# The last layer of a fused transformer kernel, worked through batch by batch

**Profiler page.** The page is one execution under the profiler, slowest core; times in us unless marked ns, Lnnn a source line. Parts: engine busy times, 40 slices in busy tenths (PEclk is TensorE's granted clock), DMA queues, the critical chain, the costliest instruction groups (busy, mean ns, idle before and its releaser), DMA issues.

```text
span 695.8 us, 8286 instructions
## 1 busy us (share of the span) xinstructions
PE 535.0 (77%) x2697; PEld 325.5 (47%) x2697; DVE 450.1 (65%) x931; ACT 307.0 (44%) x438; POOL 284.8 (41%) x654
## 2 busy tenths in 40 slices
PE   4689899999769856332259964789999984899997
PEld 4355445454335534221144744445555433576566
DVE  6484888887081799999883556688888825410013
ACT  2434677776546421012425222357676763513321
POOL 4787858878878788788202000311111100000000
PEclk9798999999999955555568967899999999799999
DMA  8000030000040100000070000000000000000001
GB/s 243 16 7 23 12 118 5 6 5 4 5 154 4 48 2 2 2 1 1 17 257 1 1 0 0 1 0 1 1 0 1 1 1 0 1 1 0 1 0 35
DMA packets 16857, 17.06 MB, mean 25 GB/s; under 512 B 12000, under 2 KB 14800, under 8 KB 16336
## 3 DMA queue, kind: packets, MB, share of 16 engines
q10 hardware_dynamic: 3552, 9.76, 4.4%
q1 hardware_dynamic: 13264, 6.78, 3.7%
HBM read 14.84 MB, written 0.59 MB: 22 GB/s over the span
## 4 chain that ended last, share of the span: by engine, by line
PE 61%; DVE 24%; ACT 7%; issue 5%; DMA 2%; ACTq 1%; DVEq 0%
PE psum L543 9%; PE psum L531 9%; PE psum L567 9%; PE psum L585 8%; PE psum L515 7%; PE psum L356 5%; PE psum L598 4%; DVE nmx L1056 4%; DVE ws L1093 3%; ACT ws L1359 2%; DVE ws L1129 2%; DVE oT L1110 2%; DVE tmp L1135 2%; PE psum L477 1%; DMA ws<-in_skew_tail 1%
## 5 line engine op out<-in xcount | busy, mean ns | idle before, releaser
L1056 DVE TENSOR_REDUCE nmx<-psum 128x1 f32<-128x512 f32 x256 | 173.7, 689 | 44.0 <-PE psum L543 41.7
L1359 ACT ACTIVATE ws<-psum 128x1024 f32<-128x1024 f32 x128 | 130.2, 1023 | 57.3 <-PE psum L515 55.6
L543 PE MATMUL psum<-km,q 128*128 128x512 f32 x256 | 114.3, 456 | 15.2 <-DVE nmx L1056 9.4
L543 PEld LDWEIGHTS psum<-km,q 128*128 128x128 f32 x256 | 49.5, 196 | 85.3 <-DVE nmx L1056 59.2
L515 PE MATMUL psum<-q,km 128*128 128x512 f32 x256 | 81.6, 403 | 5.6 <-DVE xe L1020 4.4
L1501 POOL TENSOR_SCALAR km<-k_tmp,neg_lo 128x512 fp32r<-128x512 f32 x16 | 25.1, 1567 | 134.4 <-DVE k_tmp L1036 133.7
L531 PE MATMUL psum<-ws 128*32 128x512 f32 x512 | 68.2, 604 | 9.0 <-ACT ws L1359 6.6
L356 PE MATMUL psum<-tB,WB 96*128 96x512 f32 (+1 forms) x92 | 71.9, 781 | 0.0
L567 PE MATMUL psum<-tA,WA 128*128 128x512 f32 (+1 forms) x120 | 66.3, 635 | 7.2 <-ACT G L1472 4.6
L1472 ACT ACTIVATE G<-psum 128x512 f32<-128x512 f32 (+1 forms) x60 | 35.6, 596 | 69.6 <-PE psum L356 69.6
L1513 POOL TENSOR_TENSOR inv<-prow,power 64x3 f32<-64x3 f32 x63 | 55.4, 879 | 17.7 <-DMA prow<-gv 13.2
(11 more groups left out here) (230 smaller groups left out, 880.0 us busy)
## 6 DMA issues: line engine op xcount, KB each, us to landing
ws<-in_skew_w ACTq DMA_DIRECT2D x1, 2048.0 KB, 8.1
WA<-in_wa SPq DMA_DIRECT2D x1, 1818.0 KB, 12.6
G<-in_ada ACTq DMA_DIRECT2D x3, 592.0 KB, 5.6
W<-in_w SPq DMA_DIRECT2D x1, 1440.0 KB, 16.2
ws<-in_wb SPq DMA_DIRECT2D x1, 1363.5 KB, 8.8
WA<-in_wa ACTq DMA_DIRECT2D x1, 952.0 KB, 7.5
W<-in_w ACTq DMA_DIRECT2D x2, 360.0 KB, 9.3
W<-in_wb ACTq DMA_DIRECT2D x1, 714.0 KB, 5.3
```

Source lines behind the costliest of these rows:

```text
L543: pe.matmul(o, q1[:, i % 2, qt * 128:(qt + 1) * 128], km[:, i % 3, c, :], start=True, stop=True).then_inc(filled[k], 1)
L1056: dve.tensor_reduce(nmx[:, g % 2, part * 4 + c:part * 4 + c + 1], o, AX.X, ALU.max, negate=True).then_inc(empty(job), 1)
L1359: act.activation(Pb[:, buf], psum[:, 2 * pr:2 * pr + 2, :], ACT.Exp, scale=float(D) ** -0.5).then_inc(empty(job), 1)
```

**Starting point.**

| what | value |
|---|---|
| time, median of 3 runs | 703.18 us (699.21 to 706.31) |
| the profiled execution | 697.56 us |
| its span | 695.8 us |
| TensorE (PE) busy | 535.0 us, 77% of the span |
| VectorE (DVE) busy | 450.1 us, 65% |
| ScalarE (ACT) busy | 307.0 us, 44% |
| GpSimd (POOL) busy | 284.8 us, 41% |
| mean granted TensorE clock | 0.875 |

**Task.**

```python
h = _modulate(_ln(x), sh_msa, sc_msa)
qkv = (h @ w_qkv + b_qkv).reshape(B, N, 3, nh, hd).transpose(2, 0, 3, 1, 4)
q, k, v = (qkv[0], qkv[1], qkv[2])
attn = jax.nn.softmax(jnp.einsum('bhqd,bhkd->bhqk', q, k) * hd ** (-0.5), axis=-1)
o = jnp.einsum('bhqk,bhkd->bhqd', attn, v).transpose(0, 2, 1, 3).reshape(B, N, C)
o = o @ w_proj + b_proj
x = x + g_msa[:, None, :] * o
xn = _modulate(_ln(x), sh_mlp, sc_mlp)
xf = xn.reshape(-1, C)
gate_logits = xf @ w_gate
topk_logits, topk_idx = jax.lax.top_k(gate_logits, TOP_K)
gates = jax.nn.softmax(topk_logits, axis=-1)
cw = jnp.sum(jax.nn.one_hot(topk_idx, NUM_EXPERTS, dtype=xf.dtype) * gates[..., None], axis=1)
hmid = jax.nn.gelu(jnp.einsum('tc,ech->eth', xf, w1) + b1[:, None, :], approximate=True)
eo = jnp.einsum('eth,ehc->etc', hmid, w2) + b2[:, None, :]
moe = jnp.einsum('te,etc->tc', cw, eo).reshape(B, N, C)
return x + g_mlp[:, None, :] * moe
```

**Change tried.** In the last layer, batch 0's transposes, projection, residual, norm, second transposes and logits are issued within the attention's last steps. The experts run in the order of batches (all four for batch 0, then all four for batch 1); batch 1's projection, norm and logits are issued between the first four hidden stages. The back stage of a job follows the hidden stage of the next one. The inverse roots of the last layer's norms, and the exponentials of the router, become powers on GpSimd. The statistics of the last layer's first norm are issued between the additions of the rotation. The diff, cut to its core:

```diff
+EXPERT_JOBS = [(e, b) for b in range(B) for e in range(E)]
@@ attention_mm, TensorE @@
+                        elif n == NL - 1 and u == UNITS - 3:
+                            feature_rows(s + 1, 0, 7)
+                        elif n == NL - 1 and u == UNITS - 2:
+                            feature_tails(s + 1, 0, 7)
...
+                    if n == NL - 1 and u == UNITS:
+                        pe.wait_ge(wb_done, 4 + LOW_PIECES)
+                        for pair in range(2):
+                            projection(n, s + 1, pair)
+                    if n == NL - 1 and u == UNITS + 3:
+                        feature_rows(s + 2, 0, 4)
+                        feature_tails(s + 2, 0, 5)
+                    if n == NL - 1 and u == UNITS + 6:
+                        logits(s + 2, 0, 4)
@@ behind attention_mm in the last layer, TensorE @@
+                    for k, (e, b) in enumerate(EXPERT_JOBS):
+                        hidden(n, e, b, s + 2)
+                        if k == 0:
+                            feature_rows(s + 1, 1, 6)
+                            feature_tails(s + 1, 1, 7)
+                        if k == 1:
+                            for pair in (2, 3):
+                                projection(n, s + 1, pair)
+                        if k == 2:
+                            feature_rows(s + 2, 1, 6)
+                            feature_tails(s + 2, 1, 7)
+                        if k == 3:
+                            logits(s + 2, 1, 1)
+                        if k:
+                            back(n, *EXPERT_JOBS[k - 1], (k - 1) % 2)
+                    back(n, *EXPERT_JOBS[last], last % 2)
@@ attention, VectorE @@
+                    if n == NL - 1:
+                        if u == UNITS - 3:
+                            main_rows(s + 1, n, None, 0)
+                        if u == UNITS - 1:
+                            tail_rests(s + 1, 0)
+                        if u == UNITS:
+                            residual(("proj", n), n, 0, 0)
+                            statistics(0)
+                        if u == UNITS + 2:
+                            normalise(0, by_pool=True)
+                        if u == UNITS + 3:
+                            mains(s + 2, n, 2, [0])
@@ behind the attention of the last layer, VectorE @@
+                    choose(0)
+                    mains(s + 1, n, None, [1])
+                    weigh(0)
+                    residual(("proj", n), n, 0, 1)
+                    statistics(1)
+                    normalise(1, by_pool=True)
+                    combine(*EXPERT_JOBS[0])
+                    mains(s + 2, n, 2, [1])
+                    combine(*EXPERT_JOBS[1])
+                    choose(1)
+                    combine(*EXPERT_JOBS[2])
+                    weigh(1)
+                    for e, b in EXPERT_JOBS[3:]:
+                        combine(e, b)
                 if n == 1:
                     for pair in range(T // 2):
...
+                        if pair % 2:
+                            evacuated(dve, job)
+                            statistics(pair // 2)
@@ attention and experts, ScalarE @@
+                    if n == NL - 1:
+                        if u == UNITS - 2:
+                            tails(s + 1, n, None, [0])
+                        if u == UNITS + 3:
+                            tails(s + 2, n, 2, [0])
...
+                    if n == NL - 1 and k in (0, 2):
+                        tails(s + 1 + k // 2, n, (None, 2)[k // 2], [1])
@@ GpSimd @@
+            def norm_roots(half, norm):
+                span = slice(4 * half, 4 * half + 4)
+                pool.wait_ge(var_done, norm)
+                signal(pool.tensor_tensor(rstd[:, span], vare[:, span], power[:, span], ALU.pow), rstd_pool)
+
+            def router_powers(half):
+                span = slice(4 * half, 4 * half + 4)
+                pool.wait_ge(lg_ready, half + 1)
+                signal(pool.tensor_tensor(cnt[:, 1, span], power[:, T + 3:T + 4].unsqueeze(2).broadcast_to([128, 4, E]),
+                                          cw[:, span], ALU.pow), lg_exp)
...
+            for half in range(B):
+                norm_roots(half, 4 * B + half + 1)
             attention(NL - 1)
+            for half in range(B):
+                norm_roots(half, 5 * B + half + 1)
+                router_powers(half)
```

More of the change, by code:

```diff
@@ L190, in build @@
         dev = sb("dev", [128, T])
-        power = sb("power", [128, T + 3])
+        power = sb("power", [128, T + 4])
         sgn = sb("sgn", [128, ROT])
@@ L262, in build @@
         xe_nat = sem("xe_nat")
-        xe_dup = sem("xe_dup")
-        tB_done = sem("tB_done")
+        xe_dup = [sem(f"features{b}_in") for b in range(B)]
+        tB_done = [sem(f"tails{b}_done") for b in range(B)]
         hi_done = sem("hi_done")
@@ L335, in in_order, with tail_scratch @@
             return ap.rearrange("p (a u v) -> p a u v", u=4, v=4) if s == 3 else ap
+        def tail_scratch(s, half):
+            return k_tmp[32:64, :] if s > 7 and half == 0 else tBf[32:64, half * L:(half + 1) * L]
         def head_block(b, u, hh):
@@ L469, in subspace_map, with feature_rows, feature_tails @@
                     pe.matmul(o[0:96, C:2 * C], UTx[rows, 128:224], RU[rows, :], start=True, stop=True).then_inc(filled[4], 1)
+            def feature_rows(s, half, k):
+                pe.wait_ge(xe_dup[half], s + 1)
+                o = claim(("tA", s, half), k)
+                for j in range(4):
+                    last = pe.transpose(o[:, j * 128:(j + 1) * 128], xe[:, 4 * half + j, 0:128], ident[:])
+                last.then_inc(filled[k], 1)
+            def feature_tails(s, half, k):
+                o = claim(("tB", s, half), k)
+                for j in range(4):
+                    last = pe.transpose(o[0:96, j * 128:(j + 1) * 128], xe[:, 4 * half + j, 128:224], ident[:])
+                last.then_inc(filled[k], 1)
             def to_features(s, halves=range(2)):
                 for half in halves:
[L474 to L482, removed]
+                    feature_rows(s, half, 2 * half)
+                    feature_tails(s, half, 2 * half + 1)
             gram()
@@ L493, in ready, with pair_mm, projection, logits @@
                 evacuated(pe, ("tA", s, half))
[L494 to L507, removed]
+                pe.wait_ge(tB_done[half], s + 1)
+            def pair_mm(name, s, pair, k, wa, wb):
+                ready(s, pair // 2)
+                o = claim((*name, pair), k)
+                for j in range(2):
+                    tok = slice((2 * pair + j) * 128, (2 * pair + j + 1) * 128)
+                    pe.matmul(o[:, j * C:(j + 1) * C], tA[:, tok], wa, start=True, stop=False)
+                    last = tail_mm(o[:, j * C:(j + 1) * C], tB[:, tok], wb)
+                last.then_inc(filled[k], 1)
+            def projection(n, s, pair):
+                pair_mm(("proj", n), s, pair, 4 + pair, WAs[n][:, PC:PC + C], WBs[n][:, PC:PC + C])
+            def logits(s, half, k):
+                n = NL - 1
+                ready(s, half)
+                o = claim(("logits", half), k)
+                for j in range(4):
+                    tok = slice((4 * half + j) * 128, (4 * half + j + 1) * 128)
+                    pe.matmul(o[:, j * E:(j + 1) * E], tA[:, tok], WAs[n][:, GC:GC + E], start=True, stop=False)
+                    last = tail_mm(o[:, j * E:(j + 1) * E], tB[:, tok], WBs[n][:, GC:GC + E])
+                last.then_inc(filled[k], 1)
             def st_mm(n, i, kb, half):
@@ L572, in hidden, with back @@
                         mid(m)
-            def back(n, e, b):
+            def back(n, e, b, buf):
                 for m in range(1, 5):
@@ L584, in back @@
                             w += m == 4
[L585 removed]
+                            last = pe.matmul(o[:, j * C:(j + 1) * C], G[0:w, buf, m, tok], W2s[n][0:w, e, m, :],
                                              start=(m == 0), stop=(m == 4))
@@ L681, in _ @@
                     attention_mm(n, s)
[L682 to L690, removed]
-                if n == NL - 1:
[L692 to L698, removed]
@@ L699, in _ @@
-                if n < 2:
+                if n == NL - 1:
+                    pe.wait_ge(w2_in[n], 16)
+                    last = len(EXPERT_JOBS) - 1
+                    for k, (e, b) in enumerate(EXPERT_JOBS):
[14 more added lines that the diff above has]
+                    back(n, *EXPERT_JOBS[last], last % 2)
+                else:
+                    to_features(s + 1)
+                    if n == 0:
+                        pe.wait_ge(rest_in, 16)
+                        pe.wait_ge(wb_done, 2)
+                    for pair in range(T // 2):
+                        projection(n, s + 1, pair)
+                    if n == 0:
+                        generators(0)
+                    to_features(s + 2)
@@ L700, in _ @@
                     pe.wait_ge(ones_set, n + 1)
-                pe.wait_ge(w2_in[n], 16)
```

(138 more changed lines are left out.)

49 lines of the change are left out of this document (13 added, 36 removed).

**Effect.** Run time went down by 3.1%.

The changed kernel takes 681.98 us (median of four runs, 679.77 to 682.41) against 703.51 us before in the same comparison (699.21 to 706.31). The ratio is 0.9693 with a 95% interval of 0.9639 to 0.9747: faster by 3.1%, between 17.8 and 25.4 us. TensorE is busy for as long as before (535.0 us before, 535.5 after), now 79% of the span and not 77%: it waits less.

A forecast was written before the change was run, and what follows sets the result against it. The prediction took the kernel to be bound, where the change acts, by a chain across engines, not by one engine. Its terms summed to minus 17.3 us, giving 686 us, with a range of 680 to 695.

The forecast's parts named there:

- Start of the first expert: Last layer's drain and gap: batch 0's chain moves into the drain, lengthening it 3.5 us; first expert near 583, minus 17.6 us.
- the low clock: First expert's products after the gap: they no longer meet TensorE's lowered granted clock, minus 1.7 us.
- Batch 1's work among the experts: Last layer's experts: batch 1's half of the gap's TensorE work comes back there, plus 5.3 us.
- bank waits: Among the experts, where batch 1's work comes back: waits for banks, plus 1.5 us.
- The waits at each second hidden stage: Experts: four waits of 0.77 us for the activation's bank go, as another job's back stage stands between, minus 3 us.
- The attention's start: Last layer's first norm: square root, four small VectorE steps and part of the statistics leave the path, minus 1.8 us.
- The way to a slower end: Drain's eight steps stretched from 2.9 to 6 us, batch 1's work waiting as before: about 708 us; slower, chance 0.04.

**Why the prediction was right.**

The prediction was 686 us with a range of 680 to 695; 681.98 us was measured. Its mechanism, that batch 0's chain leaves the path when it runs within the attention's drain (its last eight steps, which have no maxima), is the main cause: in the traces it makes 16.5 of the 19.1 us that the last layer gained. With batch 0's transposes, projection, norm and logits put back behind the attention, and everything else of the change kept, the kernel took 700.87 us, which is no faster than before (ratio 0.9994, 0.9964 to 1.0025). Splitting the batches alone puts 5.3 us of batch 1's work among the experts, where TensorE is the limit, and shortens the gap, from the attention's last transposes to the first expert product, by 3.5 us only, because one batch's chain of waits is nearly as long as that of two.

- Start of the first expert, forecast 17.6 us earlier. In the traces the gap shrank by 21.24 us (21.73 to 0.49) and the drain grew by 2.92 us where 3.5 was estimated: 18.3 us. The step held.
- What the gap was made of. The prediction called it a chain across engines and charged the low clock 1.7 us, in the first expert. With batch 0 behind the attention and TensorE kept busy by extra products, the granted clock stayed at 1.00 in place of 0.50, and the part from the drain's first step to the end became 4.3 us shorter, 2.64 of it in the gap itself. The other 12.2 us that separate that kernel from the changed one are the chain's, at the same clock. The chain was the larger part, and the clock's part was undersized, though the forecast of the start had it inside without naming it.
- Batch 1's work among the experts, forecast at 5.3 us and 1.5 us of bank waits. Between the neighbouring products its transposes took 0.94 and 1.70 us, the projection 1.40 and the logits 1.25: 5.3 us, of which a bank wait is 0.66. So the two terms together were 1.5 us too large.
- The waits at each second hidden stage, forecast at 3 us for four. Two jobs took 21.32 us where an expert had taken 22.33, so 4 us for four. The kernel before with nothing but the new order of the experts took 4.6 us less (2.2 to 6.9). The term was 1 us too small.
- The attention's start, forecast 1.8 us earlier. This is the step that missed in the two profiles compared. The normalised rows did reach TensorE 1.65 us earlier after the rotation's first product (9.28 and not 10.93 us behind it), but within the attention's first steps a pair of products took 2.04 us where it had taken 1.10, and only 0.65 us was left. Between 400 and 460 us the mean granted clock was 0.72 in the profiled run after the change and 0.77 before. What the step is worth is not settled by two profiles: from the rotation's first product to the same product some 42 us later, three kernels that take the first norm's roots as before took 42.7, 42.8 and 45.8 us, and four that take them on GpSimd 42.0, 42.0, 42.7 and 42.7, so the clock moved this stretch by more than the step. Whether the earlier start brought the lower clock is open: all four profiles with it show 0.72 between 400 and 460 us, and of the three without it two show 0.77 and one 0.66.

With the sizes from the traces the sum is -18.3 + 5.3 - 4.0 - 1.7 - 0.65, about -19.4 us, and the last layer gained 19.1 us there, where the forecast had 17.3: three terms came out 0.7, 1.5 and 1.0 us better than forecast and the attention's start 1.15 us worse, so the errors cancelled in part. The medians differ by 21.5 us (17.8 to 25.4); the rest is within what the runs of the kernel before spread (697.62 to 705.9 us).

The way to a slower end that the prediction named, queues that catch on each other in the drain, came about only in small: one step grew by 0.38 us behind ScalarE's inserted work. GpSimd's power took 1.04 us and VectorE waited 1.22 us for it, at a place where nobody waited for VectorE. With the second norm's roots taken by ScalarE instead, the next scores waited 2.03 us behind two table loads, and the traces show 3.5 us more from the drain's first step to the end. By the medians that kernel took 5.1 us more than the changed one. So moving this norm's roots to GpSimd was not the main part of the gain, but it kept the drain free of that. What the powers of the layer's first norm and of the router are worth by themselves was not measured.

**What to carry to other kernels.**

In this kernel a chain of short steps over several engines cost its latency, not its work: 12 us of TensorE work stood in a gap of 21.7 us, and halving the work by splitting the batch took off only 3.5 us. What pays is to run the chain of one half beside something that is already limited by other waits, here the last steps of a software pipeline whose busiest engine has run out of work; check for each queue that the inserted step is ready before its place comes, and keep functions with another table off the engine that the pipeline waits for. Extra work on the limiting engine (here 4.6 us among the experts, and a wait of 0.66 us) has to be set against that, and an order that puts another job between two stages that share a bank can pay for most of it (here 4 us).

**What the runs showed of the hardware.**

- Extra products did not always hold TensorE's clock. With six products put into the gap of the kernel before, TensorE was busy for 7.81 of 8 us at 2.4 GHz, and the clock still fell to 1.2 GHz in the transposes and logits that followed, and stayed there into the first expert's products (0.51 in the five us from 604); with products in all three idle stretches of the kernel that has batch 0 behind the attention (5.78 of 6, 5.31 of 6 us busy) it stayed at 2.4 GHz. The Trainium skill's page "TensorE: Matmul & The Clock Gate", section "HAM oscillation — how this bites in real kernels", describes a kernel in which the wait between two bursts of products costs the clock each time. The runs with batch 0 behind the attention agree: 0.50 with its waits of 2.20, 5.27 and 2.41 us, 1.00 with them filled.
- The same instructions met different clocks from one profile to the next: between 45 and 80 us the mean was 0.90 in the profile before and 0.80 after, and the changed kernel fell about 1.9 us behind there, in a part that the change doesn't touch. In seven profiles of seven kernels that mean lay between 0.76 and 0.90, and the rotation's transposes, ahead of everything that the change moves, stood between 409.48 and 417.29 us. Spans of single profiles should be compared piece by piece from a common instruction.
- A table load on ScalarE took 1.28 us, and a square root between two exponentials cost two of them: from the end of one exponential (567.86 us) to the start of the next (570.70) there were 2.84 us in all, the root's 0.21 us included. The Trainium skill's page "ScalarE: Activation LUTs", section "What ACT_TABLE_LOAD costs", gives 1283 ns for the load, as measured here, and a further 1380 ns of drain for each switch, which this trace doesn't show: there the two switches and the root fit into 2.84 us, and the measurement decides.
- A power on GpSimd took 1.04 us for 128x4 values and 2.90 us for 128x16.
